# Graph network: eight largest places of every 128 columns in one pass of the neighbour search, one-hots of the ranking in wide instructions

### What does this kernel compute?

```python
N, E, D = 3125, 103125, 64          # nodes, edges (100000 in both directions, and self loops), width

# layer 1 (edge layer), h = x of the convolution layer, normalized
x_row, x_col = x[row], x[col]        # row, col = src, dst
h = jnp.concatenate([x_row, x_col - x_row], axis=1)
h = jax.nn.relu(h @ W1 + b1)
h = h @ W2 + b2
out = jax.ops.segment_max(h, row, num_segments=N)
out = jnp.where(jnp.isfinite(out), out, jnp.zeros_like(out))
x = _layernorm(x + out)
```

### What was edited?

The blocks of columns shrink from 384 to 128 (`BW` from 3 to 1, so 25 blocks instead of 9), the flag for the narrow variant asks for at most 8 distinct neighbours in a block instead of 16, and the search takes the eight largest of each block once: the masking and the second pass are gone, and the candidates are 200 instead of 144. The search of a window has 6 pieces instead of 12, one in each half of the first three rounds. In `edge_features`, the 25 triples of one-hot instructions with four rotating buffers become one comparison and two products over 128x625 elements, and five comparisons over 128x640; the 25 matmuls wait once for each five.

```diff
--- before.py
+++ after.py
@@ -32,12 +32,12 @@
 NO_NODE = 4000.0
 CUT = 512
 SLICES = [(c, min(CUT, NP - c)) for c in range(0, NP, CUT)]
-BW = 3
+BW = 1
 NB = -(-W // BW)
 MAXR = -(-NP // 8)
 MINR = 3
 CLASSES = 16
-NARROW = 16.0
+NARROW = 8.0
 PACKED = 3.0
 WHOLE = 2.0 ** 24
 EPS = 1e-5
@@ -870,6 +870,7 @@
     with ExitStack() as ctx:
         CW = CLASSES * W
         PAD = 256
+        FEW = 5
         sb = lambda n, s, d: ctx.enter_context(nc.sbuf_tensor(f"ef_{n}", s, d))
         sem = lambda n: k.sem(f"ef_{n}")
         wt = sb("wt", [D + 1, 2, 2 * D], F32)
@@ -883,8 +884,9 @@
         rank_i = sb("rank_i", [P, W], I32)
         at_i = sb("at_i", [P, 2, W], I32)
         at = sb("at", [P, 2, W], F32)
-        hot_p = [sb(f"hot_p{u}", [P, P], F32) for u in range(4)]
-        hot_w = [sb(f"hot_w{u}", [P, 2, W], F32) for u in range(4)]
+        hot_p = sb("hot_p", [P, W, P], F32)
+        hit_w = sb("hit_w", [P, W, W], F32)
+        hot_w = sb("hot_w", [P, W, 2, W], F32)
         full = sb("full", [P, P], F32)
         most = sb("most", [P, 2], F32)
         top = sb("top", [1, 2], F32)
@@ -968,14 +970,16 @@
             own.did(v.tensor_scalar(at_i[:, 1, :], rank_i[:, :], P.bit_length() - 1, None, ALU.arith_shift_right))
             own.wait()
             own.do(v.tensor_copy(at[:, :, :], at_i[:, :, :]))
-            for w in range(W):
-                if w >= 4:
-                    v.wait_ge(placed, w - 3)
-                v.tensor_scalar(hot_p[w % 4][:, :], k.iota_p[:, :], at[:, 0, w:w + 1], None, ALU.is_equal)
-                for j, value in enumerate((k.number, k.uniq)):
-                    last = v.tensor_scalar(hot_w[w % 4][:, j, :], k.iota_p[:, 0:W], at[:, 1, w:w + 1],
-                                           value[:, w:w + 1], ALU.is_equal, ALU.mult)
-                last.then_inc(hots, 1)
+            wide = lambda t: t.unsqueeze(2).broadcast_to([P, W, W])
+            own.do(v.tensor_tensor(hit_w[:, :, :], k.iota_p[:, 0:W].unsqueeze(1).broadcast_to([P, W, W]),
+                                   wide(at[:, 1, :]), ALU.is_equal))
+            for j, value in enumerate((k.number, k.uniq)):
+                own.did(v.tensor_tensor(hot_w[:, :, j, :], hit_w[:, :, :], wide(value[:, :]), ALU.mult))
+            own.wait()
+            for w in range(0, W, FEW):
+                v.tensor_tensor(hot_p[:, w:w + FEW, :], k.iota_p[:, :].unsqueeze(1).broadcast_to([P, FEW, P]),
+                                at[:, 0, w:w + FEW].unsqueeze(2).broadcast_to([P, FEW, P]),
+                                ALU.is_equal).then_inc(hots, 1)
 
             v.wait_ge(most_t, 1)
             own.do(v.tensor_reduce(top[:, :], pt[0:1, P:3 * P].rearrange("a (m p) -> a m p", m=2), AX.X, ALU.max))
@@ -986,7 +990,7 @@
             own.did(v.tensor_scalar(way[:, 2:3], over[:, :], float(W - 1), 1.0, ALU.mult, ALU.add))
             own.did(v.tensor_scalar(way[:, 3:4], over[:, :], float(T + k.cnt_fixed), 1.0, ALU.mult, ALU.add))
 
-            v.wait_ge(placed, W)
+            v.wait_ge(placed, 1)
             own.did(v.tensor_copy(k.order[:, :], pm[:, 0:W]))
             own.did(v.tensor_copy(k.uniq[:, :], pm[:, W:2 * W]))
             own.wait()
@@ -1040,9 +1044,11 @@
                 features(n, w, m)
                 if n == 4:
                     for u in range(W):
-                        pe.wait_ge(hots, u + 1)
-                        pe.matmul(pm[:, 0:2 * W], hot_p[u % 4][:, :], hot_w[u % 4][:, :, :].rearrange("p a w -> p (a w)"),
-                                  start=(u == 0), stop=(u == W - 1)).then_inc(placed, 1)
+                        if u % FEW == 0:
+                            pe.wait_ge(hots, u // FEW + 1)
+                        last = pe.matmul(pm[:, 0:2 * W], hot_p[:, u, :], hot_w[:, u, :, :].rearrange("p a w -> p (a w)"),
+                                         start=(u == 0), stop=(u == W - 1))
+                    last.then_inc(placed, 1)
                 if n == 5:
                     pe.wait_ge(sorted_ok, 1)
                     pe.transpose(pt[:, 0:P], k.uniq[:, :], k.ident[:, :]).then_inc(sorted_t, 1)
@@ -1084,7 +1090,7 @@
         RING = 2 * MAXR
         BLOCKS = [(c, min(BW * P, NP - c)) for c in range(0, NP, BW * P)]
         THIRD = -(-NB // 3)
-        CW = 16 * NB if narrow else NP
+        CW = 8 * NB if narrow else NP
         place = sb("place", [P, NP], I16)
         BUFS = 3
         raw = sb("raw", [P, BUFS, NP + 4 * D], U16)
@@ -1212,8 +1218,8 @@
 
                     part, third = piece // 3, piece % 3
                     blocks = range(third * THIRD, min(NB, (third + 1) * THIRD))
-                    y.at(w * (4 + 3 * NB))
-                    y.n = 4 + (part - 1) * NB + blocks.start if part else third + (third > 0)
+                    y.at(w * (4 + NB))
+                    y.n = 4 + blocks.start if part else third + (third > 0)
                     if part == 0:
                         cols = slice(blocks.start * BW * P, min(NP, blocks.stop * BW * P))
                         v.wait_ge(raw_in, (w + 1) * 16)
@@ -1227,7 +1233,7 @@
                         if third == 2:
                             v.sem_inc(raw_free, 1)
                             if not narrow:
-                                v.sem_inc(own_y, 3 * NB)
+                                v.sem_inc(own_y, NB)
                         return
                     if not narrow:
                         return
@@ -1235,16 +1241,9 @@
                     v.sem_inc(passed[1], 1)
                     for b in blocks:
                         c, wd = BLOCKS[b]
-                        row = left[:, c:c + wd]
-                        if part == 2:
-
-                            eighth = cand[:, b * 8 + 7:b * 8 + 8]
-                            y.did(v.scalar_tensor_tensor(row, row, eighth, row, ALU.is_lt, ALU.mult))
-                        else:
-                            o = (part // 2 * NB + b) * 8
-                            y.did(v.max(cand[:, o:o + 8], row))
+                        y.did(v.max(cand[:, b * 8:b * 8 + 8], left[:, c:c + wd]))
                     wait_alone(v, own_y, y.base + y.n, passed[1])
-                PIECES = 12
+                PIECES = 6
                 AT_ONCE = PIECES // (2 * MINR)
 
                 def take(w, g):
```

### What did one profiled run look like?

How to read it: one execution, slowest core, us unless ns; L and a number is a source line. 1 busy time by engine, 2 the same in 40 slices (tenths; PEclk the granted TensorE clock), 3 DMA queues, 4 the chain that set the end, 5 groups by cost and what they waited for, 6 DMA issues and landing times. The chain is left out here.

```text
span 4992.7 us, 99660 instructions
## 1 busy us (share of the span) xinstructions
PE 3556.1 (71%) x30232; PEld 2709.8 (54%) x30233; DVE 3435.8 (69%) x8289; ACT 1357.4 (27%) x2732; POOL 1039.5 (21%) x1062
## 2 busy tenths in 40 slices
PE   4777767761544444343448999979999799989997
PEld 2333367751444443333335555545555489977996
DVE  7898857666566665665645777737777677767776
ACT  2444434010111111111114655635565500011000
POOL 0000000004777777666640000000000000000000
PEclk8999979865555555555558999979999789988998
DMA  2333345622222222221111211111112121112110
GB/s 56 118 98 118 98 159 190 242 93 73 64 63 61 61 67 61 56 63 55 48 38 61 78 66 66 59 48 66 66 66 74 42 70 53 46 37 83 46 53 26
DMA packets 234391, 372.84 MB, mean 75 GB/s; under 512 B 167983, under 2 KB 177317, under 8 KB 234198
## 3 DMA queue, kind: packets, MB, share of 16 engines
q1 hardware_dynamic: 196438, 266.57, 16.5%
q0 software_dynamic: 34160, 83.88, 6.0%
q10 hardware_dynamic: 3600, 20.48, 1.0%
HBM read 270.92 MB, written 99.93 MB: 74 GB/s over the span
## 5 line engine op out<-in xcount | busy, mean ns | idle before, releaser
L1178 POOL DMA_INDIRECT en_got<-edge_q,en_now x928 | 938.6, 1011 | 412.0 <-issue 264.2
L1385 PE MATMUL en_t<-ident,en_got 128*128 128x128 f32 x928 | 256.8, 432 | 830.2 <-DVE en_got L1277 830.1
L1385 PEld LDWEIGHTS en_t<-ident,en_got 128*128 128x128 f32 x928 | 169.9, 221 | 881.0 <-DVE en_got L1277 880.8
L467 PE MATMUL cnt_ps<-cnt_hot_l,cnt_hot_k 128*128 128x400 bf16 x1600 | 339.6, 352 | 145.7 <-DVE cnt_hot_l L430 126.3
L1978 PE MATMUL r0s_ps<-hp,r0s_bits 128*128 128x194 bf16 x5000 | 418.6, 247 | 10.4 <-DVE r0s_bits L1938 10.4
L1978 PEld LDWEIGHTS r0s_ps<-hp,r0s_bits 128*128 128x128 f16 x5000 | 418.1, 98 | 10.8 <-issue 10.5
L1978 PE MATMUL r1s_ps<-hp,r1s_bits 128*128 128x192 bf16 x5000 | 414.5, 246 | 10.5 <-DVE r1s_bits L1938 10.5
L1437 ACT ACTIVATE en_hid<-en_t 128x512 f32<-128x512 f32 x232 | 138.5, 597 | 1039.2 <-PE en_t L1385 1022.8
L1978 PEld LDWEIGHTS r1s_ps<-hp,r1s_bits 128*128 128x128 f16 x5000 | 414.1, 97 | 10.8 <-issue 10.6
L1393 PEld LDWEIGHTS en_o<-en_w2s,en_hid 128*128 128x128 f32 x1856 | 413.5, 331 | 0.0
L1393 PE MATMUL en_o<-en_w2s,en_hid 128*128 128x64 f32 x1856 | 409.6, 408 | 0.0
(11 more groups left out here) (416 smaller groups left out, 6272.1 us busy)
## 6 DMA issues: line engine op xcount, KB each, us to landing
count_panels<-cnt_panel SPq DMA_DIRECT2D x25, 800.0 KB, 3.4
type_panels<-cnt_panel SPq DMA_DIRECT2D x25, 800.0 KB, 5.1
source_rows<-cnt_panel SPq DMA_DIRECT2D x25, 800.0 KB, 8.2
c0s_panel<-count_panels SPq DMA_DIRECT2D x25, 800.0 KB, 4.3
count_rows<-c0s_rows ACTq DMA_DIRECT2D x25, 800.0 KB, 3.4
c1s_panel<-count_panels SPq DMA_DIRECT2D x25, 800.0 KB, 5.5
c1s_rows<-count_rows SPq DMA_DIRECT2D x25, 800.0 KB, 7.3
a0s_no_row<-count_rows SPq DMA_DIRECT2D x25, 800.0 KB, 5.9
```

The lines of the kernel that those rows point to most:

```text
L467: last = pe.matmul(ps[u][:, c * CUT:c * CUT + LO], halves[:, c, :], lows, start=fresh, stop=True, skip_group_check=True)
L1178: pool.indirect_dma_start(out=got[:, i, j, :], out_offset=None, in_=k.q[:, :], in_offset=bass.IndirectOffsetOnAxis(ap=now[i][:, j:j + 1], ...
L1385: last = pe.transpose(tps[i % 2][:, j * P:(j + 1) * P], got[:, i, j, :], k.ident[:, :])
```

### What were the times without the change?

| what | value |
|---|---|
| time, median of 2 | 4991.48 us (4989.73 to 4993.23) |
| time of the profiled execution | 4994.4 us |
| its span | 4992.7 us |
| VectorE (DVE) busy | 3435.8 us, 69% |
| TensorE (PE) busy | 3556.1 us, 71% |
| ScalarE (ACT) busy | 1357.4 us, 27% |
| GpSimd (POOL) busy | 1039.5 us, 21% |
| instructions | 99660 |

### Did it help?

Faster: a run takes 2.7% less time than it did.

The changed kernel takes 4857.86 us (4854.83 to 4860.89, 2 runs) against 4991.48 us: a ratio of 0.973, 95% interval 0.9713 to 0.9747. It is 133.6 us faster; 4878 us were forecast.

A forecast was written before the change was run, and what follows sets the result against it. The prediction took GpSimd's 928 gathers, kept waiting by a late VectorE, to bound the edge layer. It summed 4991 - 95 (gather waits) - 10 (earlier start) - 8 (one-hots) = 4878 us, range 4840 to 5290 us.

The forecast's parts named there:

- What bounds the stage: Edge layer: GpSimd's 928 indirect gathers are the longest line, 938.6 us busy, with 147.8 us waiting for VectorE's late supplies.
- lateness above all into the last windows: Edge layer: VectorE supplies the gathers late mostly in the last windows, which have few rounds but still a full search.
- VectorE's loss of search work: Window search: VectorE loses about 160 us of MAX8 and masking, and some 30 us of waits between pieces.
- the forecast 173: Window search after the change: 25 MAX8 over 128 places a window, 625 x 0.276 = 173 us.
- a forecast 14: Rounds of the edge layer: candidates grow from 144 to 200, costing about 0.12 us in each of 116 rounds, 14 us.
- 95 us of the gathers' waits: GpSimd's gathers: 95 of their 147.8 us of waits vanish, as VectorE's 175 us exceed what GpSimd can use.
- an earlier start: Start of the gathers: 10 us saved, because the first two searches precede the first rows.
- 8 us for the one-hots of the ranking: Ranking: one-hots shrink from 21.6 to about 7 us, but 25 matmuls follow with less overlap; 8 us less.
- The rival in the data: Edge search: over 8 neighbours in some 128 columns forces the wide variant, about 5270 us; slower by over 2%, chance 0.36.
- 0.7 pairs of node and block: Input data: of some 78,000 such pairs, about 0.7 expected with nine or more neighbours, at a mean of 1.3 a block.
- The wide variant's own terms: Wide search: 750 us for 116 rounds and 60 of copies, against 350 of search left out and 100 of VectorE slack.

### Why was the prediction right in its time and wrong in its sum?

**What caused the outcome.** About two thirds of the 133.6 us came from something that the diff does not show: VectorE no longer fetches code each time it returns to the start of its window loop, the loop that it goes round once for each of most of the 25 windows of 128 nodes. Before, VectorE stood idle for about 8 us there, 178.6 us in all over the 24 first copies of a window, and five packets of 8 KB of instructions came in for each window, four of them in that idle time; afterwards it is 2.9 us, 67.6 us in all, and the instruction queue has 46 packets instead of 153. The old kernel with nothing changed but 230 one-column memsets ahead of the loop showed the same (64.9 us, 50 packets) and took 4911.82 instead of 5000.06 us, 88.2 us less. With the one-hots of the ranking changed alone and the whole old search kept, it was 89.7 us. The other third is the lighter search: with the return cheap in both, the kernel with the old search (and the new one-hots) and the kernel with the new search (and the old one-hots) took 4908.42 and 4858.31 us, 50.1 us apart. Either part of the change alone already made the return cheap: the search changed alone gave 139.8 us, so the one-hots add nothing that shows once the search is changed.

**What bounds the stage: right.** The prediction said that GpSimd's 928 gathers are the long line of work and that VectorE is late in supplying them. The waits of the gathers went from 147.8 to 22.1 us. It put this lateness above all into the last windows: 89.0 of the 147.8 us lay behind 2000 us,

```profile
POOL en_got L1178 <- ACT en_now L1419: 49.3, 20, 5.6
POOL en_got L1178 <- PE en_t L1385: 39.7, 36, 2.3
```

in the waits of GpSimd before, 2000 to 2570 us. VectorE's waits for gathered rows went from 48.3 to 323.1 us. The stretch from the first to the last gather shrank by 132.3 us.

**VectorE's loss of search work: right in kind, too large in effect.** The 625 MAX8 over 128 places took 128.4 us, not the forecast 173: consecutive MAX8 overlap in the trace (9 of them in 1.84 us, where one lasts 0.28). The prediction added up means of single instructions where the old group of 400 already showed 199.1 us for 400 x 0.549 = 219.6. The longer list of candidates cost 6.8 us in MAX8 (36.1 to 42.9) and 6.7 in masking (43.0 to 49.7), 13.5 us against a forecast 14. The forecast took 95 us of the gathers' waits and 10 us of an earlier start for this work; its measured worth is 50.1 us. The earlier start came about (from GpSimd's first work in the stage to the first gather it is 8.6 us less), so the term that was too large is the 95. The same was seen from the other side: 166.6 us of MAX8 put back into the changed kernel cost only 21 us. The trace before held the reason: what a part of VectorE's work is worth depends on how far VectorE is the late one, and the 178.6 us at the loop's return added to its lateness. That row, the longest wait of VectorE in the stage, is not in the prediction, which so took it as a constant of the loop.

The profiled spans of the kernels with the one-hots changed alone and with everything changed are 54.0 us apart (4913.2 and 4859.2). Their rows show 35.8 us as less idle time before the gathers (329.6 to 293.8) and 21.3 us as shorter gathers (941.2 to 919.9). The second was not forecast. In the kernel before, gathers of 1.9 us instead of 0.94 stand beside VectorE's marking of places. The Trainium skill, GPSIMD Engine Reference, says that GpSimd shares its SBUF interfaces with VectorE and meets contention where VectorE's instruction has two SBUF inputs; the marking and the masking are of that kind. The trace agrees for the marking: in the kernel before all 14 gathers over 1.5 us overlap one. With the masking gone the mean gather fell from 1014 to 991 ns. The masking can be only part of it. With the masking gone but every MAX8 over 384 places, the gathers took 929.1 us, so 12.1 of the 21.3 us went without shorter MAX8; and with nothing changed but 73 memsets ahead of the loop they took 911.3 instead of 919.9 us. No run took the masking away alone, so this cause is argued, not shown.

**The one-hots: too large in what they do, blind to what they move.** Forecast were 8 us for the one-hots of the ranking, with VectorE's part falling from 21.6 us to about 7. The ranking itself became 1.8 us shorter, from the first one-hot to the copy of the order, and two reductions over the longer block table gave 1.1 us back. VectorE's part did fall, to 6.2 us, but from 15, as the 75 old instructions overlapped; and the 25 matmuls that take the one-hots end the stretch either way. The timeline of the kernel before

```profile
1089.93 15.07 PE L1044 MATMUL ef_pm<-ef_hot_w,ef_hot_p 128*128 128x50 f32 x50 [0.88 <-DVE ef_hot_w L976]
...
1105.17 0.16 DVE L990 CAST order<-ef_pm 128x25 int32<-128x25 f32 x1
```

and of the kernel after

```profile
1096.50 10.91 PE L1049 MATMUL ef_pm<-ef_hot_w,ef_hot_p 128*128 128x50 f32 x50 [3.42 <-DVE ef_hot_p L980]
...
1107.45 0.18 DVE L994 CAST order<-ef_pm 128x25 int32<-128x25 f32 x1 [7.09 <-PE ef_pm L1049]
```

show the matmuls starting 0.8 us after the first one-hot before and 3.3 us after it afterwards, and taking 10.9 us by themselves. Nearly all that the one-hots did to the whole kernel, 89.7 us, came through the place of the loop's code.

**The rival in the data: did not happen.** The narrow variant, which needs at most 8 neighbours of a node in every 128 columns, ran. The prediction held it for little likelier than the wide one and gave 0.36 to a kernel slower by over 2%, from an estimate of 0.7 pairs of node and block with nine or more neighbours; these inputs have none, which was luck, and the range of 450 us was the price of not knowing. The wide variant's own terms (4991 + 750 + 60 - 350 - 100) also add up to some 5350 us and not to the stated 5270, above the range's upper end of 5290; no run shows that case.

So it was luck that the forecast of 4878 us lay only 20 us from the measured time: one term that was too large (95 + 10 + 8 us for 50 and 1) stood in for one that was missing (about 90). The step that failed was to leave VectorE's idle time at the return of its loop out of the sum, as if it were fixed; it fell by 111 us.

**What stays open.** Which places of the loop make its return dear. One form was tried, a boundary that the loop must not reach over at 894 to 901 in a listing of VectorE's instructions; a changed kernel whose loop lay over it returned cheaply. The listing leaves instructions out, so its numbers are good for differences at most: it gives the old loop 214 and the new one 206, while the trace, which records waits and branches too, has 280 and 261 of VectorE's instructions between the first two ends of the loop, in a pass that runs each part of its code at most once, so the code is at least that long. The Trainium skill, Advanced Engine Details and Errata, ISA Cache, gives 32 KB in two lines of 256 instructions each. By that, a loop of more than 256 instructions lies in two lines from some starts and in three, more than are held, from others, and only the latter would be fetched anew at each return. The old loop, slow at one start and fast at two others, agrees with that, and so does a shorter loop that was fast at all four of its starts; but no run shows where the lines lie, so this is argued, not shown. Nor was the new search run with the dear return, so how much of its 50 us would be seen there is unknown.

### What carries over to other kernels?

When an edit ahead of or inside a hot loop changes the time by more than its own work, look at the idle time "issue" at the top of the loop and at the instruction queue's packets, before crediting the work. A large idle gap in which an engine waits for nothing, once per iteration, is a term of its own and may go or come with a few dozen instructions elsewhere (67 fewer here, or 230 more); it can be tested by adding useless instructions ahead of the loop. And work taken off an engine is worth only as much as that engine is late: here 167 us of MAX8 were worth 21 us.

### What was not expected of the hardware?

The return of one and the same loop cost VectorE about 8 us at one place of the program, with five 8 KB packets of instructions for each window, and 2.8 us with none at another; over 24 windows that was 113.7 us of idle time (178.6 to 64.9) and 88.2 us of the kernel. Adding 230 instructions made the kernel 1.8% faster.
